# Second layer norm split: the subtraction on ScalarE, the division after the quantised product

## The chip, the cores and the metric

One Trainium2 chip; the kernel runs on 8 NeuronCores, each with 16 of the 128 sequences (1,024 tokens, eight tiles of 128). The cores exchange nothing. The time is that of the slowest core, in device microseconds (us).

## The reference

One transformer layer in float32. Attention comes first: `x1 = x + attention(layernorm(x), ctx)`, an mLSTM form with 8 heads of 16. Then the feed-forward part, the one that the change touches:

```
xn   = (x1 - mean) / sqrt(var + 1e-5)            # per token, 128 features
gate = fp4(xn) @ fp4(w_gate).T                    # 352 columns
up   = fp4(xn) @ fp4(w_up).T
h    = silu(gate) * up
out  = x1 + fp4(h) @ fp4(w_down).T

fp4(v), in blocks of 16: scale = max(max|v| / 6, 1e-12)
                         v / scale rounded to 0, .5, 1, 1.5, 2, 3, 4, 6, times scale
```

A block's rounded values do not depend on a positive factor common to the token, and its scale is proportional to that factor, as long as the floor 1e-12 is divided by the factor too.

## The kernel before

The tokens lie on the 128 partitions. Eight tiles t of 128 tokens are handled in four pairs u in the second layer norm and the quantising of xn, and tile by tile in the feed-forward part (the last tile in two parts, so nine parts i). Each engine's order is one list written out by hand, a list of (step, index); an engine runs its list strictly in order, and every step first waits for the semaphores of what it reads. There is no planner.

For a pair u the steps are, in the order of the data: x1 is made by GpSimd for pairs 0 and 1 (`weigh_heads`, L372; `residual`, L377) and by VectorE for pairs 2 and 3 (L777, L782); VectorE makes the mean and variance (`ln2_stats` L791, `ln2_mean` L796); ScalarE makes one over the deviation from them (`ln2_log` L524, `ln2_rstd` L529); VectorE applies both to each tile (`ln2_apply` L800); VectorE takes the block maximum (`x_max` L807), the scale (`x_wide` L812) and its inverse (L817); VectorE (pairs 0, 1) or GpSimd (2, 3) multiplies by it (`x_scale` L822, L384). Rounding goes by a square on ScalarE (L542), a magic constant (L547), a sum on VectorE (`x_round` L828) and a difference and a product on GpSimd (L400, L406). TensorE then transposes the result (`x_turn` L1046), ScalarE copies it out of PSUM (L551), and TensorE multiplies it with both weight matrices (`gate_up` L1057, L1060). ScalarE's silu (L558) needs another table of functions, loaded at L602 after the last `ln2_rstd`.

For a part i VectorE makes `h_product` (L836), `h_max` (L842), `h_wide` (L848), `h_inverse` (L854), `h_scale` (L863) and `h_round` (L870), with ScalarE's square and magic step (L567, L574) between the last two; GpSimd makes the grid and the quantised h (L414, L422), VectorE those of the last two parts (L879, L887). TensorE transposes (L1074) and multiplies (L1094), ScalarE copies out (L580, L585).

In VectorE's list the steps of the second layer norm lie between those of the attention of later tiles: `c_product` (L746), `variance` (L767), `scale_heads` (L771). TensorE's list has matmuls of zeros between its steps (`keep_busy` L1101): four ahead of the first `gate_up`, fourteen ahead of the second `x_turn`.

Of the kernel before, what the change touches and what calls it, by code (L numbers as in the profile page):

```python
# [1 line left out]

# [8 lines left out]
ALU = mybir.AluOpType  # L11
ACT = mybir.ActivationFunctionType
# [3 lines left out]
P = 128  # L16
# [4 lines left out]
IP = 384  # L21
# [3 lines left out]
T = TOK // P  # L25
U = T // 2
XB, IB = E // BLK, I // BLK
WB = 2 * 3 * XB + IP // BLK
G2 = 2 * 2 * NH
LN_EPS, HEAD_EPS, NORM_EPS = 1e-5, 1e-6, 1e-6  # L30
MASKED = -1e30
RING = 4
# [7 lines left out]
TO_ZERO = 1.0 + 2.0 ** -22  # L40
# [25 lines left out]
def xattn_ffn(nc, x, ctxT, v2, pack, c16, wts, out):  # L66
    with ExitStack() as ctx:
        def sb(name, shape, dt=F32):
            return ctx.enter_context(nc.sbuf_tensor(name, shape, dt))

        def sem(name):
            return ctx.enter_context(nc.semaphore(name))
# [5 lines left out]
        pk = sb("pk", [P, PACK])  # L78
        cb = sb("cb", [P, C16], BF16)
        wall = sb("wall", [P, WB, BLK])  # L80
        small = sb("small", [P, 2])
        keep = sb("keep", [P, 2, S])
        drop = sb("drop", [P, 2, S])
        ident, head_mask, a4_mask = pk[:, PK["ident"]], pk[:, PK["head"]], pk[:, PK["a4"]]
# [3 lines left out]

        wkv = sb("wkv", [P, G2])
        q_tok = sb("q_tok", [P, T, E])  # L90
# [45 lines left out]
        x1 = sb("x1", [P, T, E])  # L136
# [3 lines left out]
        mv2 = sb("mv2", [P, T, 2])  # L140
        lnv2 = sb("lnv2", [P, T])
        rstd2 = sb("rstd2", [P, T])
        xn = sb("xn", [P, T, E])
        xmax = sb("xmax", [P, T * XB])
        xsz = sb("xsz", [P, T * XB])
# [8 lines left out]
        silu = [sb(f"silu{i}", [P, I]) for i in range(RING)]  # L154
        h = [sb(f"h{i}", [P, IB, BLK]) for i in range(RING)]
# [44 lines left out]
        s_small = sem("small_constants_set")  # L200
# [100 lines left out]
        def _(pool):  # L301
            g = nc.gpsimd
            g.memset(small[:, 0:1], LN_EPS).then_inc(s_small, 1)
            g.memset(small[:, 1:2], HEAD_EPS ** 0.5 * NORM_EPS).then_inc(s_small, 1)
            g.memset(qbd[:], 0.0).then_inc(s_qz, 1)
            g.memset(keep[:, :, 1:S], 1.0).then_inc(s_scanc, 1)
            g.memset(keep[:, :, 0:1], 0.0).then_inc(s_scanc, 1)
# [130 lines left out]
        def _(act):  # L438
            a = nc.scalar
            a.preload_act_table_set("natural_log_exp_and_others")  # L440


            act.wait_ge(s_small, 2)
            for r in range(2):
                q4 = slice(4 * r, 4 * r + 4)
                act.wait_ge(s_mv1, 4 * r + 4)
# [45 lines left out]
            for j in range(A4 // 2, A4):  # L492
                a.activation(row1[S:P, j], n1[S:P].rearrange("p (b s) -> p b s", s=S), ACT.Copy,
                             scale=a4_mask[S:P, j:j + 1]).then_inc(s_row1hi, 1)
# [26 lines left out]
            def ln2_log(u):  # L521
                r = slice(2 * u, 2 * u + 2)
                act.wait_ge(s_mv2, 2 * u + 2)
                a.activation(lnv2[:, r], mv2[:, r, 1], ACT.Ln, bias=small[:, 0:1]).then_inc(s_ln2, 1)  # L524

            def ln2_rstd(u):
                r = slice(2 * u, 2 * u + 2)
                act.wait_ge(s_ln2, u + 1)
                a.activation(rstd2[:, r], lnv2[:, r], ACT.Exp, scale=-0.5).then_inc(s_rstd2, 1)  # L529

            def copy_weights(c):
                act.wait_ge(s_wtr, c + 1)
                dst = (wT[:, 0, :], wT[:, 1, :], wdT[:].rearrange("p c n -> p (c n)"))[c]
                a.activation(dst, WTR[c][:, 0:IP], ACT.Copy).then_inc(s_wev, 1)

            def square_x(u):
                r = slice(2 * u * XB, 2 * (u + 1) * XB)
# [16 lines left out]
            def silu_gate(i):  # L554
                t, cut = PARTS[i]
                act.wait_ge(s_gu, t + 1)
                wait(act, s_h, t + 1 - RING)
                a.activation(silu[t % RING][:, columns(cut)], GG[t][:, columns(cut)], ACT.Silu).then_inc(s_silu, 1)  # L558

            def square_h(i):  # L560
                t, cut = PARTS[i]
# [43 lines left out]
            for step, index in (  # L605
                    (exp_m, 0), (exp_d, 0), (exp_d, 1), (copy_em, 0), (exp_d, 2), (square_w, 0), (exp_d, 3),
                    (square_w, 1), (square_w, 2), (squares, 0), (square_norm, 0), (head_log, 0), (head_scale, 0),
                    (squares, 1), (square_norm, 1), (exp_d, 4), (head_log, 1), (exp_d, 5), (head_scale, 1),
                    (exp_d, 6), (ln2_log, 0), (ln2_rstd, 0), (squares, 2), (square_norm, 2), (exp_d, 7),
                    (square_x, 0), (head_log, 2), (magic_x, 0), (head_scale, 2), (copy_weights, 0), (ln2_log, 1),  # L610
                    (ln2_rstd, 1), (copy_weights, 1), (squares, 3), (square_norm, 3), (copy_xqT, 0),
                    (copy_weights, 2), (head_log, 3), (head_scale, 3), (ln2_log, 2), (ln2_rstd, 2), (square_x, 1),
                    (magic_x, 1), (ln2_log, 3), (ln2_rstd, 3), (silu_table, 0), (silu_gate, 0), (silu_gate, 1),
                    (square_x, 2), (magic_x, 2), (copy_xqT, 1), (square_x, 3), (magic_x, 3), (silu_gate, 2),
                    (square_h, 0), (silu_gate, 3), (magic_h, 0), (copy_xqT, 2), (square_h, 1), (magic_h, 1),
                    (copy_xqT, 3), (silu_gate, 4), (square_h, 2), (magic_h, 2), (square_h, 3), (silu_gate, 5),
                    (magic_h, 3), (silu_gate, 6), (copy_hqT, 0), (square_h, 4), (silu_gate, 7), (magic_h, 4),
                    (silu_gate, 8), (copy_hqT, 1), (copy_out, 0), (copy_hqT, 2), (square_h, 5), (copy_out, 1),
                    (magic_h, 5), (copy_hqT, 3), (square_h, 6), (copy_out, 2), (magic_h, 6), (copy_out, 3),
                    (copy_hqT, 4), (square_h, 7), (magic_h, 7), (copy_hqT, 5), (square_h, 8), (copy_out, 4),  # L620
                    (magic_h, 8), (copy_out, 5), (copy_hqT, 6), (copy_hqT, 7), (copy_hqT, 8), (copy_out, 6),
                    (copy_out, 7),
            ):
                step(index)

        @block.vector
        def _(dve):
            v = nc.vector
# [166 lines left out]
                for t in (2 * u, 2 * u + 1):  # L795
                    v.bn_aggr(mv2[:, t, :], st2[:, t, :]).then_inc(s_mv2, 1)  # L796

            def ln2_apply(t):
                dve.wait_ge(s_rstd2, t // 2 + 1)
                v.tensor_scalar(xn[:, t, :], x1[:, t, :], mv2[:, t, 0:1], rstd2[:, t:t + 1],  # L800
                                ALU.subtract, ALU.mult).then_inc(s_xn, 1)


            def x_max(u):
                r = slice(2 * u * XB, 2 * (u + 1) * XB)
                dve.wait_ge(s_xn, 2 * u + 2)
# [2 lines left out]
            def x_wide(u):  # L809
                r = slice(2 * u * XB, 2 * (u + 1) * XB)  # L810
                dve.wait_ge(s_xmax, u + 1)
                v.tensor_scalar(xsz[:, r], xmax[:, r], TO_ZERO / 6.0, 1e-12, ALU.mult, ALU.max).then_inc(s_xsz, 1)  # L812

            def x_inverse(u):
                r = slice(2 * u * XB, 2 * (u + 1) * XB)
# [15 lines left out]
            def h_product(i):  # L831

                t, cut = PARTS[i]
                dve.wait_ge(s_silu, i + 1)
                wait(dve, s_hy, t + 1 - RING)
                v.tensor_tensor(h[t % RING][:, cut].rearrange("p b d -> p (b d)"), silu[t % RING][:, columns(cut)],  # L836
                                GU[t][:, columns(cut)], ALU.mult).then_inc(s_h, 1)

            def h_max(i):
                t, cut = PARTS[i]  # L840
# [56 lines left out]
            for step, index in (  # L897
# [2 lines left out]
                    (c_product, 3), (magic_w, 1), (normaliser, 0), (magic_w, 2), (normaliser_done, 0),  # L900
                    (variance, 0), (normaliser, 1), (normaliser_done, 1), (scale_heads, 0), (variance, 1),
                    (c_product, 4), (scale_heads, 1), (c_product, 5), (ln2_stats, 0), (ln2_mean, 0),
                    (c_product, 6), (ln2_apply, 0), (ln2_apply, 1), (x_max, 0), (normaliser, 2), (x_wide, 0),
                    (normaliser_done, 2), (x_inverse, 0), (ln2_stats, 1), (x_scale, 0), (variance, 2),
                    (c_product, 7), (x_round, 0), (scale_heads, 2), (ln2_mean, 1), (weigh_heads_late, 2),
                    (normaliser, 3), (residual_late, 2), (normaliser_done, 3), (ln2_apply, 2), (ln2_stats, 2),
                    (ln2_apply, 3), (variance, 3), (x_max, 1), (ln2_mean, 2), (x_wide, 1), (scale_heads, 3),
                    (x_inverse, 1), (weigh_heads_late, 3), (x_scale, 1), (residual_late, 3), (ln2_apply, 4),
                    (ln2_stats, 3), (ln2_apply, 5), (ln2_mean, 3), (x_max, 2), (x_round, 1), (x_wide, 2),
                    (ln2_apply, 6), (x_inverse, 2), (ln2_apply, 7), (x_max, 3), (x_wide, 3), (x_inverse, 3),  # L910
                    (h_product, 0), (h_product, 1), (h_max, 0), (h_max, 1), (h_wide, 0), (x_round, 2),
                    (x_round, 3), (h_wide, 1), (h_inverse, 0), (h_inverse, 1), (h_scale, 0), (h_scale, 1),
                    (h_product, 2), (h_max, 2), (h_product, 3), (h_wide, 2), (h_max, 3), (h_inverse, 2),
# [276 lines left out]
```

## Time and profile before

| what | value |
|---|---|
| median of 3 runs | 81.72 us |
| lowest, highest run | 81.34, 82.71 us |
| profiled execution, span of its slowest core (core 0) | 81.0 us |
| spans of the eight cores in it | 79.1 to 81.0 us |
| VectorE busy | 65.4 us, 81% of the span, 189 instructions |
| ScalarE busy | 43.9 us, 54%, 117 instructions |
| GpSimd busy | 47.3 us, 58%, 67 instructions |
| TensorE busy (matmul) | 66.2 us, 82%, 423 instructions |

The span runs from the first to the last instruction of a core. Of the profiled execution only the spans are recorded, not a device time of its own, so what lies around the span is read as the difference to the runs: 0.3 us to the lowest, 0.7 us to the median. A busy share is an average over stages, and TensorE's share holds the matmuls of zeros.

### The profile page before, as it was taken

The numbers are of one execution on the slowest core, as the hardware profiler recorded it, in microseconds if no ns is written. First come the engines' busy times: TensorE is split into PE (matmuls) and PEld (weight loads), VectorE is DVE, ScalarE is ACT, GpSimd is POOL, SyncE is SP. The second block draws the span as 40 slices with busy tenths as digits, with TensorE's granted clock in tenths as the row PEclk, the third lists the DMA queues.
The fourth block names the chain that finished last, engine by engine and source line by source line (L and its number), as shares of the span: only waits on it lengthen the run. The fifth ranks groups of instructions, "written<-read, shape, count | busy, mean of one in ns | idle before, by whom it ended". The sixth has DMA issues, their size and how long they took to land.

```text
span 81.0 us, 1404 instructions; the slowest of 8 cores (79.1 to 81.0 us)
## 1 busy us (share of the span) xinstructions
PE 66.2 (82%) x423; PEld 48.6 (60%) x423; DVE 65.4 (81%) x189; ACT 43.9 (54%) x117; POOL 47.3 (58%) x67
## 2 busy tenths in 40 slices
PE   5980299998999979999449999999887397797780
PEld 2310299987777768887349465455535276666570
DVE  3799133069999996799999999989999999999800
ACT  6022053934157874932476759557876355678540
POOL 7932006930077899999833007549999997488000
PEclk9999999999999999999965569999999999999999
DMA  0979999000000000000000000000000000101102
GB/s 23 263 99 202 354 334 315 34 0 0 0 0 4 8 0 0 0 0 8 0 4 0 0 0 0 0 0 4 0 0 0 0 4 8 65 0 65 64 1 65
DMA packets 1879, 3.90 MB, mean 48 GB/s; under 512 B 208, under 2 KB 976, under 8 KB 1872
## 3 DMA queue, kind: packets, MB, share of 16 engines
q1 hardware_dynamic: 1872, 3.81, 16.8%
q8 instruction: 3, 0.05, 0.3%
q14 instruction: 4, 0.03, 0.1%
HBM read 3.29 MB, written 0.52 MB: 47 GB/s over the span
## 4 chain that ended last, share of the span: by engine, by line
PE 38%; DVE 36%; DMA 9%; issue 9%; ACT 3%; SPq 2%; DVEq 0%
DMA ctx_T<-ctxT 9%; PE ps L1101 6%; PE ps L982 5%; PE ps L946 4%; PE ps L1020 4%; DVE hsz L848 4%; PE ps L953 4%; DVE hs L870 4%; DVE hy L863 4%; DVE hmax L842 3%; DVE h L836 3%; DVE C L746 3%; PE ps L938 2%; PE ps L1057 2%; PE ps L1037 2%
## 5 line engine op out<-in xcount | busy, mean ns | idle before, releaser
L982 PE MATMUL ps<-qbd,kTm 128*128 128x256 f32 x32 | 10.2, 472 | 0.0
L1057 PE MATMUL ps<-wT,xqT 128*128 128x352 f32 x16 | 6.9, 517 | 2.2 <-DVE h L836 2.1
L414 POOL TENSOR_TENSOR hg<-hs,hw 128x352 bf16<-128x352 f32 x7 | 7.3, 1041 | 2.2 <-DVE hs L870 2.1
L400 POOL TENSOR_TENSOR xg<-xs,xw 128x256 bf16<-128x256 f32 x4 | 3.0, 758 | 9.1 <-DVE xs L828 9.1
L982 PEld LDWEIGHTS ps<-qbd,kTm 128*128 128x128 f32 x32 | 7.5, 247 | 1.3
L1020 PE MATMUL ps<-vbd,C 128*64 128x34 f32 x128 | 5.2, 235 | 2.7 <-DVE C L746 2.7
L1094 PE MATMUL ps<-wdT,hqT 128*128 128x128 f32 x48 | 6.5, 278 | 1.0 <-ACT hqT L580 1.0
L1020 PEld LDWEIGHTS ps<-vbd,C 128*64 128x64 f32 x128 | 4.6, 148 | 4.0 <-DVE C L746 3.4
L863 DVE TENSOR_TENSOR hy<-h,hinv 128x352 f32<-128x352 f32 (+2 forms) x9 | 6.9, 775 | 0.1
L567 ACT ACTIVATE hsq<-hy 128x352 bf16<-128x352 f32 (+2 forms) x9 | 4.2, 464 | 5.1 <-DVE hy L863 4.9
L946 PE MATMUL ps<-wkv,ctx_T 128*128 128x32 f32 x16 | 3.8, 392 | 3.7 <-DMA ctx_T<-ctxT 3.7
L1101 PE MATMUL ps<-warm 128*128 128x512 bf16 x24 | 6.9, 422 | 0.0
L322 POOL TENSOR_TENSOR vbd<-v_raw,v_mean 64x1024 f32<-64x1024 f32 x2 | 3.9, 1929 | 5.1 <-DVE v_mean L671 5.0
L1094 PEld LDWEIGHTS ps<-wdT,hqT 128*128 128x128 f32 x48 | 5.8, 192 | 1.4 <-issue 1.4
L946 PEld LDWEIGHTS ps<-wkv,ctx_T 128*128 128x128 f32 x16 | 3.7, 330 | 4.6 <-issue 4.6
L1060 PE MATMUL ps<-wT,xqT 128*128 128x352 f32 x16 | 6.4, 480 | 0.0
L422 POOL TENSOR_TENSOR hq<-hg,hsz 128x352 f32<-128x352 bf16 x7 | 6.2, 891 | 0.2
L932 PE MATMUL ps<-warm 128*128 128x512 bf16 x11 | 4.9, 629 | 1.0 <-DVE warm L630 1.0
L1057 PEld LDWEIGHTS ps<-wT,xqT 128*128 128x128 f32 x16 | 3.0, 209 | 4.3 <-issue 3.4
L746 DVE SCALAR_TENSOR_TENSOR C<-ps,D 128x512 f32<-128x512 f32 x8 | 5.2, 664 | 0.0
L500 ACT ACTIVATE D<-ps 128x512 f32<-128x512 f32 x8 | 4.7, 592 | 0.7 <-PE ps L1004 0.6
L558 ACT ACTIVATE silu<-ps 128x352 f32<-128x352 f32 (+2 forms) x9 | 3.7, 424 | 2.1 <-PE ps L1060 2.1
(132 smaller groups left out, 183.8 us busy)
## 6 DMA issues: line engine op xcount, KB each, us to landing
cb<-c SPq DMA_DIRECT2D x1, 904.0 KB, 10.6
wall<-wts SPq DMA_DIRECT2D x1, 576.0 KB, 11.6
x_all<-x SPq DMA_DIRECT2D x2, 256.0 KB, 3.2
ctx_T<-ctxT SPq DMA_DIRECT2D x2, 256.0 KB, 7.4
v_raw<-v SPq DMA_DIRECT2D x1, 512.0 KB, 8.3
out<-out_sb SPq DMA_DIRECT2D x3, 128.0 KB, 1.8
pk<-pack SPq DMA_DIRECT2D x1, 195.0 KB, 5.7
out<-out_sb SPq DMA_DIRECT2D x2, 64.0 KB, 1.6
```

Of the source, the lines that this page charges most:

```text
L414: g.tensor_tensor(hg[t % RING][:, cut], hs[t % RING][:, cut], hw[t % RING][:, cut], ALU.subtract).then_inc(s_hg, 1)
L422: g.tensor_tensor(hq_blocks(i), hg[t % RING][:, cut], of_blocks(hsz, i), ALU.mult).then_inc(s_hq, 1)
L746: v.scalar_tensor_tensor(out=C[t % RING][:].rearrange("p b a s -> p (b a s)"), in0=LG[t][:], scalar=DH ** -0.5, in1=D[t % RING][:].rearran ...
L863: v.tensor_tensor(hy[t % RING][:, cut], h[t % RING][:, cut], of_blocks(hinv, i), ALU.mult).then_inc(s_hy, 1)
L932: te.matmul(WARMUP[:], warm[:], warm[:].unsqueeze(1).broadcast_to([P, 4, P]), start=True, stop=True)
L946: te.matmul(GKV[:, t * G2:(t + 1) * G2], ctx_T[:, t * P:(t + 1) * P], wkv[:], start=True, stop=True).then_inc(s_gkv, 1)
L982: mm = te.matmul(LG[t][:, b2 * 256:(b2 + 1) * 256], kTm[:, b].rearrange("p h s -> p (h s)"), qbd[:, b].rearrange("p a s -> p (a s)"), star ...
L1020: mm = te.matmul(G[u][S * b2:S * b2 + S, at:at + H2 * (DH + 1)], C[t % RING][:, b2, a4, :], vbd[:, (2 * t + b2) * A4 + a4].rearrange("p h ...
L1057: te.matmul(GG[t][:, 0:I], xqT[:, t, :], wT[:, 0, 0:I], start=True, stop=True)
L1060: te.matmul(GU[t][:, 0:I], xqT[:, t, :], wT[:, 1, 0:I], start=True, stop=True).then_inc(s_gu, 1)
L1094: mm = te.matmul(DN[t], hqT[t % RING][:, c, :], wdT[:, c, :], start=False, stop=(c == 2))
L1101: te.matmul(HTR[0][:], warm[:], warm[:].unsqueeze(1).broadcast_to([P, 4, P]), start=True, stop=True)
```

## The change

The tile `xn` now holds mean minus x1, not divided by the deviation, and is made by ScalarE (`centre`, an Identity activation with scale -1 and the mean as bias, one for each tile); `ln2_apply` and its eight instructions on VectorE are gone. The minus sign is taken back by negating both weight matrices as they are copied (an immediate scale). The floor 1e-12 of the block scale becomes 1e-12 times the deviation, made by ScalarE (`ln2_floor`, one for each pair), and `x_wide` takes it as a second tensor, broadcast over the 8 blocks. One over the deviation enters as a per-partition scale in silu and as a per-partition scalar in `h_product`.

```diff
+            g.memset(small[:, 2:3], LN_FLOOR).then_inc(s_small, 1)     # log(1e-12), GpSimd
...
+            def centre(u):
+                for t in (2 * u, 2 * u + 1):
+                    act.wait_ge(s_mv2, t + 1)
+                    a.activation(xn[:, t, :], x1[:, t, :], ACT.Identity, bias=mv2[:, t, 0:1], scale=-1.0
+                                 ).then_inc(s_xn, 1)
+            def ln2_floor(u):
+                r = slice(2 * u, 2 * u + 2)
+                act.wait_ge(s_ln2, u + 1)
+                a.activation(xfloor[:, r], lnv2[:, r], ACT.Exp, bias=small[:, 2:3], scale=0.5).then_inc(s_xfloor, 1)
...
-                a.activation(dst, WTR[c][:, 0:IP], ACT.Copy).then_inc(s_wev, 1)
+                a.activation(dst, WTR[c][:, 0:IP], ACT.Copy, scale=-1.0 if c < 2 else 1.0).then_inc(s_wev, 1)
...
                 act.wait_ge(s_gu, t + 1)
+                act.wait_ge(s_rstd2, t // 2 + 1)
                 wait(act, s_h, t + 1 - RING)
-                a.activation(silu[t % RING][:, columns(cut)], GG[t][:, columns(cut)], ACT.Silu).then_inc(s_silu, 1)
+                a.activation(silu[t % RING][:, columns(cut)], GG[t][:, columns(cut)], ACT.Silu,
+                             scale=rstd2[:, t:t + 1]).then_inc(s_silu, 1)
...
-            def ln2_apply(t):
-                dve.wait_ge(s_rstd2, t // 2 + 1)
-                v.tensor_scalar(xn[:, t, :], x1[:, t, :], mv2[:, t, 0:1], rstd2[:, t:t + 1],
-                                ALU.subtract, ALU.mult).then_inc(s_xn, 1)
...
-                v.tensor_scalar(xsz[:, r], xmax[:, r], TO_ZERO / 6.0, 1e-12, ALU.mult, ALU.max).then_inc(s_xsz, 1)
+                dve.wait_ge(s_xfloor, u + 1)
+                floor = xfloor[:, 2 * u:2 * u + 2].unsqueeze(2).broadcast_to([P, 2, XB])
+                v.scalar_tensor_tensor(out=xsz[:, r].rearrange("p (t b) -> p t b", b=XB),
+                                       in0=xmax[:, r].rearrange("p (t b) -> p t b", b=XB), scalar=TO_ZERO / 6.0,
+                                       in1=floor, op0=ALU.mult, op1=ALU.max).then_inc(s_xsz, 1)
...
-                v.tensor_tensor(h[t % RING][:, cut].rearrange("p b d -> p (b d)"), silu[t % RING][:, columns(cut)],
-                                GU[t][:, columns(cut)], ALU.mult).then_inc(s_h, 1)
+                dve.wait_ge(s_rstd2, t // 2 + 1)
+                v.scalar_tensor_tensor(out=h[t % RING][:, cut].rearrange("p b d -> p (b d)"),
+                                       in0=GU[t][:, columns(cut)], scalar=rstd2[:, t:t + 1],
+                                       in1=silu[t % RING][:, columns(cut)], op0=ALU.mult, op1=ALU.mult
+                                       ).then_inc(s_h, 1)
```

In the lists, ScalarE has (centre, u) right ahead of (ln2_log, u) and (ln2_floor, u) between (ln2_log, u) and (ln2_rstd, u), for all four pairs; VectorE's list loses the eight (ln2_apply, t); nothing else moves.

## Rows read from the trace of the kernel before

**Rows 1.** Waits of VectorE, whole span: who waited for whom, total us, times, longest
```profile
DVE att L771 <- ACT fac L519: 0.4, 2, 0.2
DVE xs L828 <- ACT xsq L542: 0.2, 1, 0.2
```

**Rows 2.** Windows: stretch, length, busy PE, PEld, DVE, ACT, POOL, clock, DMA
```profile
44.00:48.00 4.00, 4.00 (x11) 2.28 (x10) 3.83 (x18) 2.78 (x10) 0.00 (x0) 0.52 0.00 0
...
60.00:70.00 10.00, 6.77 (x40) 4.90 (x39) 10.00 (x20) 5.98 (x17) 8.89 (x10) 1.00 0.01 2
```

**Rows 3.** Timeline of VectorE, pair 0: start, duration, instruction
```profile
36.09 0.25 DVE L796 BATCH_NORM_AGGREGATE mv<-st 128x2 f32<-128x6 f32 x2
...
36.94 0.95 DVE L800 TENSOR_SCALAR xn<-x,mv,rstd 128x128 f32<-128x128 f32 x1
...
37.81 0.77 DVE L800 TENSOR_SCALAR xn<-x,mv,rstd 128x128 f32<-128x128 f32 x1
...
39.60 0.42 DVE L791 BATCH_NORM_STATS2 st<-x 128x6 f32<-128x128 f32 x2
39.93 0.62 DVE L822 TENSOR_TENSOR xy<-xn,xinv 128x256 f32<-128x256 f32 x1
```

**Rows 4.** Timeline of GpSimd beside it
```profile
36.97 0.83 POOL L366 TENSOR_TENSOR wall<-wy,wscale 128x384 f32<-128x384 f32 x1
37.76 0.72 POOL L377 TENSOR_TENSOR x<-x_all,x 128x256 f32<-128x256 f32 x1
38.45 0.91 POOL L360 TENSOR_TENSOR wy<-wall,ww 128x384 f32<-128x384 f32 x1
```

**Rows 5.** Timeline of VectorE, pairs 1 to 3 and the first h_product
```profile
43.69 0.33 DVE L800 TENSOR_SCALAR xn<-x,mv,rstd 128x128 f32<-128x128 f32 x1
43.94 0.47 DVE L791 BATCH_NORM_STATS2 st<-x 128x6 f32<-128x128 f32 x2
...
44.58 0.42 DVE L767 TENSOR_REDUCE var_h<-sq 128x16 f32<-128x272 f32 x1
...
48.09 0.24 DVE L796 BATCH_NORM_AGGREGATE mv<-st 128x2 f32<-128x6 f32 x2
...
49.37 0.59 DVE L800 TENSOR_SCALAR xn<-x,mv,rstd 128x128 f32<-128x128 f32 x1
...
51.28 0.89 DVE L836 TENSOR_TENSOR h<-silu,ps 128x352 f32<-128x352 f32 x2
...
53.67 0.84 DVE L828 SCALAR_TENSOR_TENSOR xs<-xsq,xy 128x256 f32<-128x256 bf16 x1 [0.24 <-ACT xsq L542]
```

**Rows 6.** Timeline of ScalarE, last pair and first silu
```profile
48.36 0.29 ACT L524 ACTIVATE lnv<-mv,small 128x2 f32<-128x2 f32 x1 [0.53 <-DVE mv L796]
...
48.91 1.28 ACT L602 ACT_TABLE_LOAD   x1
50.20 0.82 ACT L558 ACTIVATE silu<-ps 128x352 f32<-128x352 f32 x2
```

**Rows 7.** Groups of ScalarE by form: count, busy us, mean ns, idle before
```profile
L510 ACT ACTIVATE sq<-nrm,small 128x16 f32<-128x16 f32 x4 | 1.3, 313 | 0.0
...
L515 ACT ACTIVATE ln_h<-var_h 128x16 f32<-128x16 f32 x4 | 0.9, 216 | 0.5 <-DVE var_h L767 0.5
...
L480 ACT ACTIVATE lg<-eg 128x128 f32<-128x128 f32 x1 | 0.3, 310 | 0.0
```

**Rows 8.** Groups of VectorE by form
```profile
L863 DVE TENSOR_TENSOR hy<-h,hinv 128x352 f32<-128x352 f32 x7 | 5.7, 832 | 0.0
L746 DVE SCALAR_TENSOR_TENSOR C<-ps,D 128x512 f32<-128x512 f32 x8 | 5.2, 664 | 0.0
...
L836 DVE TENSOR_TENSOR h<-silu,ps 128x352 f32<-128x352 f32 x7 | 3.4, 502 | 0.0
...
L702 DVE TENSOR_SCALAR n<-mx 128x128 bf16<-128x128 f32 x1 | 0.2, 226 | 0.0
```

**Rows 9.** Timeline of TensorE behind the last c_product
```profile
41.56 1.07 PE L1020 MATMUL ps<-vbd,C 128*64 128x34 f32 x16 [2.15 <-DVE C L746]
```

More of the change, by code:

```diff
@@ L1 @@
+import math
 from contextlib import ExitStack
@@ L29 @@
 G2 = 2 * 2 * NH
+LN_FLOOR = math.log(1e-12)
 LN_EPS, HEAD_EPS, NORM_EPS = 1e-5, 1e-6, 1e-6
@@ L80, in xattn_ffn @@
         wall = sb("wall", [P, WB, BLK])
-        small = sb("small", [P, 2])
+        small = sb("small", [P, 3])
         keep = sb("keep", [P, 2, S])
@@ L142, in xattn_ffn @@
         rstd2 = sb("rstd2", [P, T])
+        xfloor = sb("xfloor", [P, T])
         xn = sb("xn", [P, T, E])
@@ L221, in xattn_ffn @@
         s_st2, s_mv2, s_ln2, s_rstd2 = sem("ln2_stats"), sem("ln2_mean_var"), sem("ln2_log"), sem("ln2_rstd")
+        s_xfloor = sem("x_scale_floor")
         s_xn, s_xmax, s_xsz, s_xinv = sem("x_normalised"), sem("x_block_max"), sem("x_wide_scale"), sem("x_inverse")
@@ L440, in _ @@
             a.preload_act_table_set("natural_log_exp_and_others")
-            act.wait_ge(s_small, 2)
+            act.wait_ge(s_small, 3)
             for r in range(2):
@@ L608, in _ @@
                     (squares, 1), (square_norm, 1), (exp_d, 4), (head_log, 1), (exp_d, 5), (head_scale, 1),
-                    (exp_d, 6), (ln2_log, 0), (ln2_rstd, 0), (squares, 2), (square_norm, 2), (exp_d, 7),
-                    (square_x, 0), (head_log, 2), (magic_x, 0), (head_scale, 2), (copy_weights, 0), (ln2_log, 1),
+                    (exp_d, 6), (centre, 0), (ln2_log, 0), (ln2_floor, 0), (ln2_rstd, 0), (squares, 2), (square_norm, 2), (exp_d, 7),
+                    (square_x, 0), (head_log, 2), (magic_x, 0), (head_scale, 2), (copy_weights, 0), (centre, 1), (ln2_log, 1), (ln2_floor, 1),
                     (ln2_rstd, 1), (copy_weights, 1), (squares, 3), (square_norm, 3), (copy_xqT, 0),
-                    (copy_weights, 2), (head_log, 3), (head_scale, 3), (ln2_log, 2), (ln2_rstd, 2), (square_x, 1),
-                    (magic_x, 1), (ln2_log, 3), (ln2_rstd, 3), (silu_table, 0), (silu_gate, 0), (silu_gate, 1),
+                    (copy_weights, 2), (head_log, 3), (head_scale, 3), (centre, 2), (ln2_log, 2), (ln2_floor, 2), (ln2_rstd, 2), (square_x, 1),
+                    (magic_x, 1), (centre, 3), (ln2_log, 3), (ln2_floor, 3), (ln2_rstd, 3), (silu_table, 0), (silu_gate, 0), (silu_gate, 1),
                     (square_x, 2), (magic_x, 2), (copy_xqT, 1), (square_x, 3), (magic_x, 3), (silu_gate, 2),
@@ L902, in _ @@
                     (c_product, 4), (scale_heads, 1), (c_product, 5), (ln2_stats, 0), (ln2_mean, 0),
-                    (c_product, 6), (ln2_apply, 0), (ln2_apply, 1), (x_max, 0), (normaliser, 2), (x_wide, 0),
+                    (c_product, 6), (x_max, 0), (normaliser, 2), (x_wide, 0),
                     (normaliser_done, 2), (x_inverse, 0), (ln2_stats, 1), (x_scale, 0), (variance, 2),
                     (c_product, 7), (x_round, 0), (scale_heads, 2), (ln2_mean, 1), (weigh_heads_late, 2),
[L906 to L910, printed above, removed]
+                    (normaliser, 3), (residual_late, 2), (normaliser_done, 3), (ln2_stats, 2),
+                    (variance, 3), (x_max, 1), (ln2_mean, 2), (x_wide, 1), (scale_heads, 3),
+                    (x_inverse, 1), (weigh_heads_late, 3), (x_scale, 1), (residual_late, 3), (ln2_stats, 3), (ln2_mean, 3), (x_max, 2), (x_round, 1), (x_wide, 2),
+                    (x_inverse, 2), (x_max, 3), (x_wide, 3), (x_inverse, 3),
                     (h_product, 0), (h_product, 1), (h_max, 0), (h_max, 1), (h_wide, 0), (x_round, 2),
```

## The prediction

> **What bounds the kernel now.** I read the waits of VectorE first. From the second layer norm on it waits almost never: for the head scale (0.4 us in all) and 0.2 us for one square [rows 1]. The windows say the same: between 60 and 70 us it is busy 10.00 of 10.00 us, ScalarE 5.98, and GpSimd 8.89 [rows 2]. So from the second layer norm on the end is set by VectorE's hand-written order, and ScalarE has room. Then I read the timelines of VectorE and GpSimd side by side, since a good part of VectorE's busy time is no work. The first `ln2_apply` lasts 0.95 us and the second 0.77, a later one 0.33 [rows 3, 5]; GpSimd's product starts at 36.97 and ends at 37.80, its residual runs from 37.76 to 38.48 [rows 4], and the two end at 37.89 and 38.58, each 0.1 us behind a GpSimd instruction. `x_scale` of pair 0 lasts 0.62 us in the same way [rows 3]. An instruction of VectorE on SBUF data alone thus waits until GpSimd's current one is over, and then gets in between two of them. `h_product`, with one operand in PSUM, averages 502 ns; `h_scale`, as wide but with both in SBUF, 832 [rows 8].
>
> **What is removed.** Eight `ln2_apply`: the first two take VectorE from 36.94 to 38.58, 1.64 us; five plain ones take 0.25 us from start to next start (43.69 to 43.94), 1.25 us; the last, blocked, 0.6 [rows 3, 5]. Together 3.5 us of the bounding engine. That is the most that can come; the rest of the working is about what stands behind them, at each place.
>
> **What ScalarE gets.** Eight `centre` on 128x128 from SBUF. No row has an Identity; the like form without a pointer lasts 310 ns, and a bias pointer costs 313 - 216 = 97 ns at 16 columns [rows 7], so 0.4 us each, and with an overlap of 0.1 us between neighbours (the two silu: 0.82 us together, 0.46 alone) 0.3 from start to start. Bounds: 0.2 and 0.4. Four `ln2_floor`, 128x2 with a bias pointer, like `ln2_log`: 0.29 us [rows 6], 0.2 from start to start. Nine silu with a scale pointer: +0.1 us each by the same difference. Eleven-odd tenths per pair do not matter to an engine that is 54% busy, except where VectorE waits for it.
>
> Against the move speaks a rule of the Trainium skill, page ScalarE: Activation LUTs, section Rules for kernel authors: adds and multiplies belong on VectorE, not on ScalarE. The rows agree that the instruction itself gets longer, 0.25 against 0.3 us; by the rule alone the sum would be a loss of 8 x 0.05 = 0.4 us, and it would be so if ScalarE were the bound.
>
> **Pair 0.** The means are there at 36.34 [rows 3]. `centre` runs 36.3 to 37.0, so `x_max` can start at 37.0, at once behind `c_product` 6. `x_wide` waits for log and floor: 37.0 + 0.3 + 0.3 less overlap, 37.5. But the next step but three, `ln2_stats` 1, reads x1, and GpSimd's residual ends at 38.48 [rows 4]: it starts at 38.5 instead of 39.60, and VectorE stands idle about 0.5 us. `x_scale` behind it now meets GpSimd's 38.45 to 39.36 [rows 4] and ends a run of its own 256 columns later (0.27 us, estimated at 1 ns a column), at 39.63 instead of 40.55 [rows 3]. Of 1.64 us, 0.9 stay. If it missed that gap between two GpSimd instructions, it would end as before; that is the lower bound, 0. `c_product` 7, the matmuls that waited for it at 41.56 [rows 9], the transposes, and so all of TensorE's list move by the same 0.9.
>
> **Pair 1.** `variance` 3 (44.58 [rows 5]) waits for ScalarE's squares, which stand behind `copy_weights` 1, and that behind TensorE's transposes, moved by 0.9. So the 0.5 us of `ln2_apply` 2 and 3 mostly become a wait: I take -1.0 at this point. The same goes for `scale_heads` 3, which waits already now [rows 1].
>
> **Pairs 2 and 3.** `ln2_apply` 4 and 5 stood between `residual_late` 3, `ln2_stats` 3 and `ln2_mean` 3, three steps that depend on each other, so part of their time is latency that stays; `ln2_mean` 3 ends at 47.1 instead of 48.33 [rows 5], -1.2. Then ScalarE is on the path: it waited 0.53 us for that mean, and its log, rstd and the table load follow one another, with silu from 50.20 [rows 6]. Two `centre` (0.6) and one `ln2_floor` (0.2) are put into that chain: load at 48.91 - 1.2 + 0.8 = 48.5, first silu 49.8, over at 50.35 with its 0.1. `h_product` 0 starts there instead of at 51.28 [rows 5], -0.9; VectorE, which has lost the last two `ln2_apply` as well, waits some 1.5 us for it. This is where most of the gain goes. The second silu's 0.1 us leaves -0.85. The other way in, `x_round` 3, which waited 0.24 us for the square behind TensorE's fourteen matmuls of zeros [rows 5], moves with TensorE by 0.9 and agrees.
>
> **The feed-forward part.** `h_product` becomes a scalar_tensor_tensor with a pointer. That the form costs nothing is in the rows: `c_product`, such a one on PSUM and SBUF, takes 664 ns for 512 columns, the plain product 502 for 352 [rows 8], and with 1 ns a column taken off, 152 and 150 ns are left. What a pointer costs VectorE no row isolates. `ln2_apply` with two pointers lasts 0.33 us, a tensor_scalar with immediates on as many columns 0.226 [rows 5, 8]: 0.05 each. Bounds 0 and 0.1 (the whole difference for one). Two lie before the point above, -0.05 more lost each: -0.75. The seven others are 0.35 us, of which about half falls into waits for GpSimd that get shorter by as much: 0.15 to 0.2 lost. So -0.6 at the end.
>
> **At nothing:** the third one-column memset (GpSimd then has long slack before its first use), the sign in `copy_weights` (an immediate), the scalar_tensor_tensor of `x_wide` (16 columns, waits for GpSimd before and after alike), and the added semaphore waits, whose semaphores were raised long before except that of the floor, counted above. If VectorE's sequencer is not ahead, a wait could cost 0.05 us at each of nine `h_product`; that is the reach of the upper pointer bound.
>
> **Sum.** Span 81.0 - 0.6 = 80.4 us; the median of the runs lies 0.7 above the span of the profile, so 81.1 us. With the upper costs (0.1 per pointer, `centre` 0.4 apart) the gain is 0.85 - 0.9 - 0.2, a loss of 0.2; with the lower ones it is about 1.1.
>
> **Rivals.**
> A: the gain is used up, 81.7 us. `x_scale` 0 misses its gap, or the upper costs hold. For it: the many handovers, each of which was costed just in time. Chance 0.2.
> B: TensorE's clock. The granted clock is 0.52 from 44 to 48 us [rows 2], the lower of its levels (1.2 GHz) nearly throughout, and it fell around an idle gap of 2.15 us [rows 9]. The change shortens that gap by 0.9. If the clock then stays high, the matmuls of zeros and `gate_up` end earlier and the 0.24 us wait at `x_round` 3 goes; the table load still bounds `h_product` 0, so it gives only some 0.3: 80.8 us. Chance 0.12.
> C, the slower one: the pointer is read from SBUF, and so is the silu tile; with that `h_product` could start to wait for GpSimd as `h_scale` does. Place: each of the nine `h_product`. Price: 832 - 502 = 0.33 us each [rows 8], 3.0 in all, less what the next instruction then need not wait, 0.4. It decides from 0.3 us each on: 9 x 0.28 eats the gain and 1.6 us more. Time 81.7 - 0.6 + 2.6 = 83.7 us. For it: GpSimd is busy nearly nine tenths of that part. Against it: none of the PSUM-reading products does this now, and a one-column read is short. Chance 0.1.
> The rule behind C stands in the Trainium skill, page SBUF — State Buffer, section on the ports: VectorE and GpSimd lock a shared port pair for a whole instruction, and VectorE needs it in a two-port mode or with two SBUF inputs. By that rule the blocked `ln2_apply` and `x_scale` agree with the trace; whether a pointer counts as a second input no run here shows yet.
> D: the waits that I see at pairs 1 to 3 are smaller than worked out, since `centre` starts while VectorE does other things; then most of the 3.5 us show: 81.7 - 3.5 + 1.5 = 79.7 us. Against it: the table load cannot start before `ln2_mean` 3 plus 1.3 us, whatever VectorE does. Chance 0.1.
>
> **How the numbers follow.** Forecast 0.48 (80.6 to 81.5 us), A 0.2, B 0.12, C 0.1, D 0.1. The range 80.0 to 82.6 us leaves out C and most of D and takes in the upper costs with the scatter of the runs. Two per cent, about what a measurement of this kernel can tell from no change, is 1.6 us: faster than 80.1 is D and a tail of B, 0.12; slower than 83.35 is C, 0.08; the rest, 0.8, lies between.
>
> **What would show it.** Right: VectorE idle before `ln2_stats` 1 for x1, before `variance` 3 for the squares, and for more than 1 us before the first `h_product` for silu; `centre` at 0.4 us; the table load 0.4 to 0.5 us earlier; `h_product` at 0.55 us. Wrong: `h_product` near 0.8 us (C), a granted clock that stays at 1.0 (B), no wait before the first `h_product` (D), or `centre` over 0.5 us.

## The result and the profile after

The changed kernel takes 0.9896 of the time of the kernel before, with a 95% interval of 0.9859 to 0.9933: over 20 runs each, a median of 81.42 us (80.47 to 82.72) against 82.23 us (81.34 to 83.23). Of 82.2 us that is 0.9 us less, between 0.6 and 1.2. It is within 2% and clear of no change. The forecast was 0.6 us less, 81.1 us on a base of 81.72; the three runs shown beforehand lay somewhat below the median of twenty. Some executions of every kernel are slow ones, over 1.5% above its fastest: the ratios leave them out, the medians hold them, and the profile after is of one, whose stage of interest agrees to 0.05 us with that of a fast one (e9 below).

The waits of VectorE in the changed kernel (who waited for whom, total us, times, longest) answer to [rows 1]:

```profile
DVE h L855 <- ACT silu L577: 1.4, 1, 1.4
DVE var_h L787 <- ACT sq L515: 0.9, 2, 0.7
...
DVE st L811 <- POOL x L382: 0.4, 1, 0.4
...
DVE att L791 <- ACT fac L524: 0.2, 1, 0.2
```

These are the waits that took the place of the eight instructions: 1.4 us for silu, 0.4 for GpSimd's residual, and one for the squares (0.28 of the 0.9; the other 0.7 stood in the kernel before too). The timeline of VectorE, core 0, shows where they stand; it answers to [rows 3, 5]:

```profile
37.03 0.42 DVE L821 TENSOR_REDUCE xmax<-xn 128x16 f32<-128x256 f32 x1
...
37.61 0.21 DVE L828 SCALAR_TENSOR_TENSOR xsz<-xmax,xfloor 128x16 f32<-128x16 f32 x1
...
38.52 0.49 DVE L811 BATCH_NORM_STATS2 st<-x 128x6 f32<-128x128 f32 x2 [0.40 <-POOL x L382]
38.92 0.72 DVE L840 TENSOR_TENSOR xy<-xn,xinv 128x256 f32<-128x256 f32 x1
...
43.57 0.44 DVE L787 TENSOR_REDUCE var_h<-sq 128x16 f32<-128x272 f32 x1 [0.28 <-ACT sq L515]
...
46.68 0.25 DVE L816 BATCH_NORM_AGGREGATE mv<-st 128x2 f32<-128x6 f32 x2
...
48.46 0.25 DVE L835 RECIPROCAL xinv<-xsz 128x16 f32<-128x16 f32 x1
50.10 1.08 DVE L855 SCALAR_TENSOR_TENSOR h<-ps,rstd,silu 128x352 f32<-128x352 f32 x2 [1.39 <-ACT silu L577]
```

VectorE is done with the last pair's inverse at 48.7 and starts `h_product` 0 at 50.10. What it waits for is in ScalarE's timeline, which answers to [rows 6]: two centrings, log, floor and rstd one behind the other, then the table load, then silu.

```profile
46.89 0.69 ACT L535 ACTIVATE xn<-x,mv 128x128 f32<-128x128 f32 x2 [0.21 <-DVE mv L816]
47.49 0.28 ACT L529 ACTIVATE lnv<-mv,small 128x2 f32<-128x2 f32 x1
47.81 0.30 ACT L542 ACTIVATE xfloor<-lnv,small 128x2 f32<-128x2 f32 x1
48.01 0.19 ACT L547 ACTIVATE rstd<-lnv 128x2 f32<-128x2 f32 x1
48.22 1.28 ACT L622 ACT_TABLE_LOAD   x1
49.51 1.00 ACT L577 ACTIVATE silu<-ps,rstd 128x352 f32<-128x352 f32 x2
```

The groups by form (busy us, mean ns) answer to [rows 7, 8]: a centring takes 396 ns, a floor 297, `h_product` of 352 columns 574, and `h_scale` is as blocked as before.

```profile
L884 DVE TENSOR_TENSOR hy<-h,hinv 128x352 f32<-128x352 f32 x7 | 5.6, 814 | 0.0
L855 DVE SCALAR_TENSOR_TENSOR h<-ps,rstd,silu 128x352 f32<-128x352 f32 x7 | 3.9, 574 | 1.4 <-ACT silu L577 1.4
...
L577 ACT ACTIVATE silu<-ps,rstd 128x352 f32<-128x352 f32 x7 | 3.7, 549 | 2.1 <-PE ps L1080 2.1
L535 ACT ACTIVATE xn<-x,mv 128x128 f32<-128x128 f32 x8 | 2.8, 396 | 1.5 <-DVE mv L816 1.5
L542 ACT ACTIVATE xfloor<-lnv,small 128x2 f32<-128x2 f32 x4 | 1.2, 297 | 0.1
```

**A finer ruler.** Everything ahead of `ln2_stats` 0 is untouched by the change but for one memset, and its end scatters: over the eight cores of one execution that step starts between 34.0 and 35.8 us before, 34.1 and 35.6 after. From there to the end most cores of a kernel agree to some 0.05 us. So I read from the timelines of VectorE, on each core, three distances: A, from the start of `ln2_stats` 0 to that of the first `h_product`; B, from there to the end of the last quantised h (`last_quant` 8); C, A and B and the rest of the span, 4.1 us in every kernel. The table has the medians of the eight cores, with the largest value where one stands out. Behind them stand two measurements of whole runs: the mean span of all cores in the runs that the ratio is taken from, less that of the kernel before on the same chip (two standard errors are 0.10 to 0.28 us; for the first comparison the spans of the kernel before are not on record, and e9 stands for it), and the ratio of the times, which go by the slowest core.

```
kernel                        A              B              C       span    ratio (95%)
before                        15.52 (15.71)  25.29 (25.58)  44.95           1
changed                       14.53          25.68          44.33           0.9896 (0.986 to 0.993)
e1  pointers alone            15.53 (15.70)  25.61          45.27   +0.33   1.0073 (1.003 to 1.011)
e2  no pointers               14.43          25.35          43.92   -1.11   0.9884 (0.984 to 0.993)
e3  last centring twice       15.11          25.68          44.90   -0.07   0.9999 (0.996 to 1.004)
e4  first centring twice      14.52          25.69          44.32   -0.79   0.9901 (0.986 to 0.994)
e5  last centring on VectorE  14.32          25.61          44.03   -0.95   0.9899 (0.983 to 0.997)
e6  residual first            14.20 (14.39)  25.69          44.03   -0.87   0.9889 (0.985 to 0.993)
e7  e5 and e6                 13.93 (14.19)  25.64 (25.92)  43.84   -1.25   0.9899 (0.983 to 0.997)
e8  no floor                  14.29          25.68          44.09   -0.98   0.9899 (0.984 to 0.996)
e9  changed, again            14.53          25.69          44.33   -0.66   0.9917 (0.987 to 0.997)
e10 e5, but earlier           14.01          25.69 (25.95)  43.84   -1.20   0.9843 (0.980 to 0.989)
e11 e10 and e6                13.61 (13.86)  25.69 (25.95)  43.41   -1.53   0.9830 (0.978 to 0.988)
e12 e11, gaps filled          13.62          25.69          43.41   -1.51   0.9883 (0.983 to 0.993)
```

The spans bear out C: in every kernel the change of C against 44.95 us and that of the mean span agree within 0.16 us.

So the change makes the first `h_product` 1.0 us earlier and everything behind it 0.4 us longer: 0.6 us on the median core. On one such core (core 3) VectorE loses 3.5 us in `ln2_apply` and another 0.4 in `x_wide`, the last of which had been blocked for 0.62 us. Of these 3.9 us 1.0 is gained, 2.1 stand as the three waits above (1.4, 0.4, 0.3), 0.2 lie in short gaps between dependent instructions, and 0.6 in steps that take longer from start to next start: `ln2_stats` (0.25) and `x_inverse` (0.17) above all, and `x_scale` 0, blocked for longer (0.72 instead of 0.62 us).

### The profile page after: what moved, and what is told of

Read it like the earlier page. It is cut to its first block, busy times and chain, and to the rows that moved or that the text cites. A ratio compares the mean times of both kernels' runs of the same rounds, so it can differ in the third digit from the quotient of the medians.

```text
span 79.9 us, 1421 instructions; the slowest of 8 cores (78.4 to 79.9 us)
## 1 busy us (share of the span) xinstructions
PE 63.7 (80%) x423; PEld 46.1 (58%) x423; DVE 62.4 (78%) x181; ACT 47.6 (60%) x129; POOL 47.4 (59%) x68
## 4 chain that ended last, share of the span: by engine, by line
DVE 42%; PE 14%; issue 13%; DMA 9%; ACT 9%; POOL 8%; SPq 2%; DVEq 0%; ACTq 0%
DMA ctx_T<-ctxT 9%; DVE hsz L869 5%; PE ps L966 4%; PE ps L973 4%; DVE h L855 4%; DVE hmax L863 4%; DVE hs L891 4%; DVE hy L884 3%; DVE C L766 3%; POOL wall L360 2%; PE ps L958 2%; POOL wy L365 2%; DVE wmax L749 2%; ACT xn L535 2%; PE ps L1114 2%
## 5 line engine op out<-in xcount | busy, mean ns | idle before, releaser
L1077 PE MATMUL ps<-wT,xqT 128*128 128x352 f32 x16 | 6.4, 482 | 3.3 <-DVE h L855 2.2
L1080 PE MATMUL ps<-wT,xqT 128*128 128x352 f32 x16 | 6.0, 459 | 0.0
L1121 PE MATMUL ps<-warm 128*128 128x512 bf16 x24 | 6.0, 379 | 0.0
L577 ACT ACTIVATE silu<-ps,rstd 128x352 f32<-128x352 f32 (+2 forms) x9 | 4.5, 514 | 2.1 <-PE ps L1080 2.1
L855 DVE SCALAR_TENSOR_TENSOR h<-ps,rstd,silu 128x352 f32<-128x352 f32 (+2 forms) x9 | 4.6, 523 | 1.4 <-ACT silu L577 1.4
L952 PE MATMUL ps<-warm 128*128 128x512 bf16 x11 | 4.9, 631 | 1.0 <-DVE warm L650 1.0
```

The source lines that it names most:

```text
L855: v.scalar_tensor_tensor(out=h[t % RING][:, cut].rearrange("p b d -> p (b d)"), in0=GU[t][:, columns(cut)], scalar=rstd2[:, t:t + 1], in1= ...
L1077: te.matmul(GG[t][:, 0:I], xqT[:, t, :], wT[:, 0, 0:I], start=True, stop=True)
L1080: te.matmul(GU[t][:, 0:I], xqT[:, t, :], wT[:, 1, 0:I], start=True, stop=True).then_inc(s_gu, 1)
L1121: te.matmul(HTR[0][:], warm[:], warm[:].unsqueeze(1).broadcast_to([P, 4, P]), start=True, stop=True)
```

## The experiments

All are compared by the table above; an effect of 0.3 us or less is seen in distances A to C and not in the ratios, whose intervals are 0.3 to 0.5 us to either side. Where a whole-run ratio does not tell two kernels apart I say so.

**e1, the pointers alone.** The kernel before, with only the two pointer operands, read from a tile of ones:

```diff
-                a.activation(silu..., GG..., ACT.Silu)
+                a.activation(silu..., GG..., ACT.Silu, scale=ones[:, t:t + 1])
-                v.tensor_tensor(h..., silu..., GU..., ALU.mult)
+                v.scalar_tensor_tensor(out=h..., in0=GU..., scalar=ones[:, t:t + 1], in1=silu..., op0=ALU.mult, op1=ALU.mult)
```

> The kernel before with only the two pointer operands of the change: silu gets a per-partition scale and h_product becomes a scalar_tensor_tensor with a per-partition scalar, both read from a tile of ones. Theory (a pointer only lengthens its instruction, 0.06 us on VectorE as the changed kernel's h_product of 0.57 us shows against 0.51, 0.1 us on ScalarE; part is absorbed in waits for GpSimd): 0.2 to 0.5 us slower than before. Rival (h_product with a pointer waits for GpSimd as h_scale does): 2 to 3 us slower, h_product near 0.8 us. Rival (the pointers are free in the sum, all absorbed): within 0.1 us of before.

Measured: 1.0073 of before, 0.3 to 0.9 us longer; C 0.32 us longer, all of it in B. The groups of this kernel:

```profile
L840 DVE SCALAR_TENSOR_TENSOR h<-ps,ones,silu 128x352 f32<-128x352 f32 x7 | 3.9, 563 | 0.0
...
L560 ACT ACTIVATE silu<-ps,ones 128x352 f32<-128x352 f32 x7 | 3.7, 549 | 2.1 <-PE ps L1066 2.1
```

`h_product` goes from 502 ns [rows 8] to 563, 61 ns for the pointer and the form together, and silu to 549. With the two parts of the last tile (63 and 27 ns more) that is 0.52 us, of which 0.32 reach the end; the rest goes into instructions that GpSimd blocks, since on a median core all `h_round` together get 0.13 us shorter and all `h_scale` 0.09. That `h_product` waits for GpSimd is refuted: it would show 0.8 us.

**e2, the changed kernel without them.** It leaves out the division by the deviation in silu and in the product, and is otherwise the changed kernel.

```diff
-                a.activation(silu..., GG..., ACT.Silu, scale=rstd2[:, t:t + 1])
+                a.activation(silu..., GG..., ACT.Silu)
-                v.scalar_tensor_tensor(out=h..., in0=GU..., scalar=rstd2[:, t:t + 1], in1=silu..., ...)
+                v.tensor_tensor(h..., silu..., GU..., ALU.mult)
```

> The changed kernel without the two pointers: silu and h_product as in the kernel before. It leaves out the division by the deviation, so its values differ. Theory: the pointer costs come back, 0.3 to 0.5 us faster than the changed kernel, so 1.2 to 1.5 us faster than before; the first h_product still waits over 1 us for silu. Rival (all absorbed): as the changed kernel, 0.9 us faster than before.

Measured: A 0.10 us and B 0.33 us shorter than in the changed kernel, C 0.41. The 0.10 is ScalarE's pointer in front of the first `h_product`, the 0.33 the nine of VectorE, which from the first `h_product` on never waits for silu. The ratio, 0.9884, does not tell this kernel from the changed one.

**e3 and e4, the same extra work on ScalarE at two places.** Each tile of one pair is centred twice, the first time into a scratch tile: in e3 for the last pair, in e4 for the first.

```diff
                     act.wait_ge(s_mv2, t + 1)
+                    if u == 3:       # e4: u == 0
+                        a.activation(xn2[:, t, :], x1[:, t, :], ACT.Identity, bias=mv2[:, t, 0:1], scale=-1.0)
```

> The changed kernel with two more ScalarE instructions: the centring of the last pair's two tiles is done twice, the second time into a scratch tile. Theory (the chain from the last pair's mean over ScalarE's centre, log, floor, rstd and table load to silu sets the first h_product, and through it the end): the first h_product 0.6 us later, and 0.5 to 0.6 us slower than the changed kernel. Rival (the end is set by the way over TensorE, x_round 3 and GpSimd, or some slack lies between): under 0.2 us slower than the changed kernel.

> The same doubling for the first pair. Theory (VectorE has 0.4 us of waiting for GpSimd's residual behind the first pair's x_max and x_wide, so ScalarE's lateness there is hidden up to that): ln2_stats 1 starts 0.1 to 0.3 us later at most and the whole is 0 to 0.3 us slower than the changed kernel, against 0.5 to 0.6 for the last pair. Rival (each added ScalarE instruction costs its own length, wherever it stands): 0.5 to 0.6 us, as for the last pair.

Measured: for the last pair A is 0.58 us longer, B the same, and the ratio is 0.9999, all of the gain gone. The timeline of VectorE in e3, core 0:

```profile
46.70 0.42 DVE L824 TENSOR_REDUCE xmax<-xn 128x16 f32<-128x256 f32 x1 [0.27 <-ACT xn L538]
...
49.17 1.08 DVE L858 SCALAR_TENSOR_TENSOR h<-ps,rstd,silu 128x352 f32<-128x352 f32 x2 [1.42 <-ACT silu L580]
```

The wait for silu is no longer than before, since `x_max` 3 and the steps behind it now wait for ScalarE too; what moved is the whole chain. For the first pair A, B and C are unchanged. The timeline of VectorE in e4, core 0, shows how the same 0.6 us vanish:

```profile
36.27 0.42 DVE L824 TENSOR_REDUCE xmax<-xn 128x16 f32<-128x256 f32 x1 [0.70 <-ACT xn L538]
...
37.38 0.42 DVE L814 BATCH_NORM_STATS2 st<-x 128x6 f32<-128x128 f32 x2
37.71 0.58 DVE L843 TENSOR_TENSOR xy<-xn,xinv 128x256 f32<-128x256 f32 x1
```

The wait is now 0.70 us at `x_max` and none at `ln2_stats` 1; `x_scale` 0, blocked by GpSimd's w_grid 2, lasts 0.58 instead of 0.72 us and ends at the same distance as in the changed kernel. I had left 0 to 0.3 us for it; it is 0. So an instruction on the 60%-busy ScalarE costs all of its length ahead of the table load, and nothing behind the first means.

**e5, the last centring back on VectorE**, in front of x_max 3, where VectorE had its 1.4 us of idle time:

```diff
+            def centre_v(u):
+                for t in (2 * u, 2 * u + 1):
+                    dve.wait_ge(s_mv2, t + 1)
+                    v.tensor_scalar(xn[:, t, :], x1[:, t, :], -1.0, mv2[:, t, 0:1], ALU.mult, ALU.add).then_inc(s_xn_v, 1)
...
-   ScalarE: (magic_x, 1), (centre, 3), (ln2_log, 3)
+   ScalarE: (magic_x, 1), (ln2_log, 3)
-   VectorE: (x_inverse, 2), (x_max, 3)
+   VectorE: (x_inverse, 2), (centre_v, 3), (x_max, 3)
```

> The changed kernel with the centring of the last pair alone given back to VectorE, between x_inverse 2 and x_max 3, where VectorE stands idle before the first h_product anyway. Theory (that idle time is 1.4 us and ScalarE's chain to silu bounds): silu and the first h_product 0.5 to 0.6 us earlier, 0.5 us faster than the changed kernel, 1.3 to 1.5 us faster than before. Rival (VectorE's removed instructions are what counts): two instructions more on VectorE, 0 to 0.5 us slower than the changed kernel.

Measured: only 0.21 us off A, and no wait before `h_product` 0 any more. The timelines of VectorE and GpSimd, core 0, say why:

```profile
47.31 1.18 DVE L823 TENSOR_SCALAR xn<-x,mv 128x128 f32<-128x128 f32 x2
```

```profile
47.10 0.73 POOL L406 TENSOR_TENSOR xg<-xs,xw 128x256 bf16<-128x256 f32 x1 [5.14 <-DVE xs L853]
47.78 0.62 POOL L390 TENSOR_TENSOR xy<-xn,xinv 128x256 f32<-128x256 f32 x1
```

The two centrings last 1.18 us: each gets in when one of GpSimd's instructions ends (47.83 and 48.40), as the first two `ln2_apply` had done [rows 3, 4]. My expectation of 0.5 us had counted them at 0.5. e10 tests that reading.

**e6, GpSimd's residual first**, and **e7, both edits**:

```diff
-                    (w_grid, 1), (weigh_heads, 1), (w_quant, 1), (residual, 1), (w_grid, 2), (w_quant, 2),
+                    (w_grid, 1), (weigh_heads, 1), (residual, 1), (w_quant, 1), (w_grid, 2), (w_quant, 2),
```

> The changed kernel with GpSimd's residual 1 ahead of w_quant 1 instead of behind it, so that x1 of pair 1 is there 0.7 us earlier. Theory: the 0.4 us wait of VectorE at ln2_stats 1 goes; x_scale 0 then meets w_quant 1 instead of w_grid 2; 0.3 to 0.6 us faster than the changed kernel. Rival (the chain over the table load or TensorE gives it back): under 0.15 us.

> Both edits together: the last centring on VectorE and GpSimd's residual 1 ahead of w_quant 1. Theory: the two gains add, 0.8 to 1.1 us faster than the changed kernel, 1.7 to 2.0 us faster than the kernel before. Rival (the second bound is close behind): no more than the larger of the two single gains.

Measured: e6 takes 0.3 us off C, its low end; e7 0.5 us, the sum of 0.3 and 0.3 less a little, not the 0.8 to 1.1 that I had put down from too large a part in e5. In whole runs neither is told from the changed kernel. In e6 the 0.4 us wait for the residual is gone, but VectorE now waits 0.4 us for the head scale, and 0.64 on core 0, where TensorE's clock is low (below) and its transposes stand ahead on ScalarE's list.

**e8, no floor**: `x_wide` is the tensor_scalar of before with 1e-12 itself (the floor is not multiplied by the deviation), and the four `ln2_floor` are gone.

> The changed kernel without the four floor instructions: x_wide is the tensor_scalar of the kernel before, with 1e-12 not multiplied by the deviation. Theory (ScalarE's chain behind the last mean bounds): the table load 0.2 us earlier and 0.2 us faster than the changed kernel. Rival (off the path): no change.

Measured: A 0.24 us shorter, B the same. One of the four floors stands in the chain to silu and costs its 0.2 us; the ratio does not show it.

**e9 to e12** ran on one chip. e9 is the changed kernel again. e10 is e5 with the centring of the last pair right behind `x_max` 2, where GpSimd has nothing to do; e11 adds the order of e6; e12 adds matmuls of zeros in TensorE's two idle gaps:

```diff
-   VectorE: (ln2_mean, 3), (x_max, 2), (x_round, 1),
+   VectorE: (ln2_mean, 3), (x_max, 2), (centre_v, 3), (x_round, 1),                    # e10, e11, e12
...
-   TensorE: (turn_weights, 0), (sums, 7), (turn_weights, 1), (turn_weights, 2), (x_turn, 0),
+   TensorE: (turn_weights, 0), (keep_busy, 2), (sums, 7), (turn_weights, 1), (turn_weights, 2), (keep_busy, 4), (x_turn, 0),   # e12
```

> The changed kernel itself once more, on the same chip as the next three, so that they can be set against it. Every theory: 0.985 to 0.993 of the kernel before; from ln2_stats 0 to the last instruction 44.3 us on most cores.

> As e5, but VectorE centres the last pair right behind x_max 2, where GpSimd is idle, and not behind x_inverse 2. Theory (in e5 the two centrings lasted 1.18 us, since x_grid 1 and x_scale 2 of GpSimd ran beside them, and used up the gain): they take 0.5 us, VectorE waits for silu again, first h_product 0.3 to 0.4 us earlier than in e5, 0.4 to 0.7 us faster than the changed kernel. Rival (the length comes from the instruction, not from GpSimd): 1.2 us again, as e5.

> e10 and GpSimd's residual 1 ahead of w_quant 1. Theory (the gains add): 0.7 to 1.1 us faster than the changed kernel, 1.6 to 1.9 us faster than the kernel before, so about 0.978 of it; stage from ln2_stats 0 to the end about 43.4 us. Rival (behind an earlier h_product 0 the way over TensorE and x_round 3 bounds): a wait at x_round 3 of 0.3 us or more and no more than e10.

> e11 with two and four more matmuls of zeros in TensorE's two idle gaps of this stretch (behind turn_weights 0 and behind turn_weights 2), which are 0.5 and 1.1 us long. Theory (the granted clock falls around the gaps): fewer cores with a granted clock near one half between 40 and 48 us than in e11, no wait at x_round 3, up to 0.3 us faster on cores that had it. Rival (the clock falls for other reasons): as many such cores and the same time as e11, or later by up to 0.2 us where the zeros delay sums 7.

Measured: e9 as before, 0.9917. e10: C 0.5 us less than the changed kernel, ratio 0.9843. The timeline of VectorE in e10, core 0:

```profile
45.55 0.47 DVE L823 TENSOR_SCALAR xn<-x,mv 128x128 f32<-128x128 f32 x2
...
47.98 1.08 DVE L862 SCALAR_TENSOR_TENSOR h<-ps,rstd,silu 128x352 f32<-128x352 f32 x2 [0.48 <-ACT silu L578]
```

The same two instructions take 0.47 us where GpSimd is idle, and VectorE waits for silu again, 0.48 us. e11: C 0.9 us less, the gains add, 0.9830 (0.978 to 0.988), the fastest version here and faster than the kernel before beyond its interval. e12 has on every core the C that e11 has on its best, 43.4 us, yet its ratio is 0.9883, with an interval that overlaps e11's, and the mean span is the same in both (-1.51 and -1.53 us): no gain from the matmuls is shown in whole runs.

## Right and wrong, step by step

**Pair 0: right to 0.1 us.** `x_max` 0 was put at 37.0 (37.03), `ln2_stats` 1 at 38.5 behind the residual (38.52, with a 0.40 us wait where some 0.5 was said), and the end of `x_scale` 0 at 39.63 (38.92 + 0.72 = 39.64). It did catch the gap between two of GpSimd's instructions, which rival A had doubted. One reading behind it was too wide: that an instruction of VectorE on SBUF data alone waits for GpSimd. `x_max` 0 of the kernel before ran 0.42 us in the middle of GpSimd's 0.91 us product [rows 4], and `h_max` of the changed kernel averages 504 ns beside `h_scale`'s 814:

```profile
38.61 0.42 DVE L807 TENSOR_REDUCE xmax<-xn 128x16 f32<-128x256 f32 x1
```

```profile
L863 DVE TENSOR_REDUCE hmax<-h 128x22 f32<-128x352 f32 x7 | 3.4, 504 | 0.0
```

Blocked here are the tensor_tensor with two tensors in SBUF and the tensor_scalar; the reduction is not.

**Pair 1: right.** `variance` 3 starts at 43.57 instead of 44.58, the 1.0 us that were taken, behind a wait for the squares.

**Pairs 2 and 3: right in the mechanism, small in one term.** The last mean ends at 46.93 instead of 48.33, 1.4 us earlier where 1.2 was said. The latency of the steps between was right: on core 3, a median core, it ends 1.2 us earlier, counted from `ln2_stats` 0. What core 0 gained beyond that is a wait of `scale_heads` 3 that went away:

```profile
45.71 0.42 DVE L771 TENSOR_TENSOR att<-ps,fac 128x256 f32<-128x256 f32 x1 [0.17 <-ACT fac L519]
```

The term that was small is this one: the wait was taken to stay, as one that VectorE "waits already now", and in the changed kernel it has none there. So the table load begins at 48.22, said was 48.5, and `h_product` 0 at 50.10, said was 50.35. The price of ScalarE's insertion was right: 0.6 for two centrings and 0.2 for the floor were said; e3 measured 0.58 and e8 0.24. VectorE's idle time there was to be 1.5 us and is 1.39.

**The base of the comparison was the weak step.** The sum took core 0 for the kernel. In the execution before, core 0 had lost 0.19 us ahead of its first `h_product` and 0.29 behind it against the median core (A 15.71 to 15.52, B 25.58 to 25.29). The one is the wait at `scale_heads` 3, the other the wait at `x_round` 3 [rows 5]; the median core has neither, and both lie in or behind a stretch of low clock that on core 0 lasted about 6.8 us and on the other seven 3.4. So from the layer norm to the end core 0 gained 1.1 us (C 45.43 to 44.34), and the median core 0.6. Against core 0, on which it was worked out, the sum is short by 0.5: 0.25 in A, most of it the wait at `scale_heads` 3, and some 0.2 in B, since the wait at `x_round` 3 did not move along with TensorE but went away (B 25.58 to 25.69, where 0.3 more was said). On the median core, which never had those waits, it is met: A 1.0 less, B 0.4 more. That the one number fits is thus partly luck. The ratio, with 0.6 to 1.2 us, lies between the two readings and does not choose; the mean span of the cores does, 0.66 us less in e9, give or take 0.18. Why the slowest cores gain more than the mean, 0.9 against 0.7, no run isolates.

**The pointers: mis-sized by a little.** VectorE's was 0.05 us by estimate and is 0.06 (e1). For the two ahead of `h_max` and the other seven together 0.25 to 0.3 us were lost in the sum; e1 and e2 measure 0.32 and 0.33. ScalarE's was 0.1 and is 0.10 (e2, distance A). That about half of VectorE's would be absorbed is near: 0.52 us of added length, 0.32 felt.

**The rivals.** A (81.7 us): no; the handovers held. C, the slower one: refuted by the rows, 574 and 563 ns for `h_product` while GpSimd is busy 8.20 of 10 us, against 814 ns for `h_scale` beside it. The Trainium skill, page SBUF — State Buffer, section SBUF: two separate sides, has VectorE take the port pair that it shares with GpSimd when it has two SBUF inputs; the trace does not count a one-column pointer as such an input, at least next to a tensor in PSUM. D (79.7 us): no; VectorE did wait, and e3 shows that it is ScalarE's chain it waits for: with 0.6 us more in it the first `h_product` starts 0.58 us later.

By the rule that adds belong on VectorE (Trainium skill, page ScalarE: Activation LUTs, section Rules for kernel authors) the centring should have stayed. It is right for the last pair, by e10, and of no account for the first, by e4 (the two pairs between were not tested alone): what decides is which engine's list the end hangs on at that place.

**B, TensorE's clock: half seen, half open.** The profile page's line of the granted clock in 40 slices (tenths of full speed), first the kernel before and the changed kernel, both on core 0, then e11's core 2 and e12's core 0:

```profile
PEclk9999999999999999999965569999999999999999
```

```profile
PEclk9999855555579999999999999999999999999999
```

```profile
PEclk9999955555999999999985799999999999999999
```

```profile
PEclk9999955555999999999999999999999999999999
```

In the changed kernel's profile core 0 has the lower level (0.5 of 2.4 GHz) at about 10 to 23 us only, and 1.00 from 40 to 48 us, where it had 0.52 from 44 to 48 before [rows 2]. On this core, then, both things that B said came about: the clock stayed high and the 0.24 us wait at `x_round` 3 went, and with it the one at `scale_heads` 3. The two waits make up most of what the sum missed there; the median core had neither to lose. A low stretch of this kind near 40 to 48 us stands on 8 of 8 cores in the kernel before, on 2 and 5 of 8 in two executions of the changed kernel, 1 in e10, 2 in e11, 0 in e12; but also on 1 to 6 of 8 in e1 to e8 (6 in e4). TensorE's idle gap in front of `sums` 7 shrank from 2.15 us [rows 9] to 1.25. So the direction is that of B, but the scatter between two executions of one kernel forbids calling the gap the cause. What goes with the low clock can be read: in the kernel before no loss on six cores, 0.18 us in A on core 6, and 0.19 and 0.29 on core 0; nothing in the changed kernel (e9's cores 3 and 4 have it, with A and B like the others); and about 0.25 us in A and again in B in e11, on the two cores that have it and on no other. There TensorE has become the next bound, as the same core 2 shows:

```profile
49.90 0.91 DVE L853 SCALAR_TENSOR_TENSOR xs<-xsq,xy 128x256 f32<-128x256 bf16 x1 [0.18 <-ACT xsq L561]
```

## What to carry to other kernels

Taking work off the engine that never waits gives back what lies up to the next handover: here 3.5 us of VectorE became 1.0 us, most of the rest being a wait for the other engine, whose list holds a table load in series behind the moved work. What the new form costs, here 0.4 us for the pointers, goes off that. Move an operation only at those places where the receiving engine has slack by the timeline, and leave it at the one place where the receiver's chain ends in something that cannot start early. When the head of a kernel scatters by more than the effect, measure distances inside the trace, on all cores, from a step that the change does not touch.

## What the hardware showed

Two tensor_scalar of VectorE on 128 columns from SBUF, the same in both kernels, took 0.47 us in e10, with GpSimd idle, and 1.18 us in e5, with its instructions running beside them; that a length of VectorE may be GpSimd's I had read in [rows 3, 4], and still forgot in e5. The scalar_tensor_tensor form of `x_wide` on 16 columns with two SBUF tensors averages 177 ns against 312 for the tensor_scalar of before, but the change also moved where it meets GpSimd's instructions: in e8 the tensor_scalar averages 208, so only some 31 ns of the 135 can be of the form.
